# Quartered context products in the second layer of a two-layer cross-attention kernel

### Which function is being tuned?

```python
# first layer: 16 heads of 16, self attention, then cross attention, then an MLP
scores = einsum('bhqd,bhkd->bhqk', q, k) / sqrt(16)
scores = scores * mask - 10000.0 * (1.0 - mask)
ctx = merge_heads(einsum('bhqk,bhkd->bhqd', softmax(scores), v))
x = x + ctx @ w_o + b_o

# second layer: two cross attentions with 16 heads of 128 and one more key (bias_k, bias_v), then an MLP
qh = (layer_norm(x) @ wq + bq)            # 64 tokens of a sequence
kh = concatenate([c @ wk + bk, bias_k])   # 64 keys of the same sequence, and one
vh = concatenate([c @ wv + bv, bias_v])
weights = softmax(einsum('bqhk,bthk->bhqt', qh, kh) / sqrt(128))
ctx = einsum('bhqt,bthk->bqhk', weights, vh)
x = x + ctx @ wo + bo
```

### What was edited?

PV no longer multiplies by a block diagonal. Each of its matmuls of 128 keys x 128 columns x 128 tokens becomes four of 64 x 64 x 64: rows by sequence (b), columns by half of the head's 128 features (half). So a PV has 16 matmuls (32 instructions) in place of 4 (8 instructions). The results of the two row halves go to two PSUM banks, the former PT and C, now one tensor PT_C. Since the sequences of a tile are then read side by side from two banks, the context sequences, their masks and the context tokens of the first layer's cross attention are laid out in the order 0, 2, 1, 3. `blocks` and its memsets go; ScalarE copies the turned probabilities in one activation of 128x256 instead of two of 64x256. T writes into the scores' own bank, so S waits for the copy of T two steps before in place of the softmax. In the first layer's cross attention every tile of out0 now reads columns that both ctx0 steps write, and waits for both.

```diff
@@ -43,6 +43,7 @@
 SCALE0 = float(1.0 / np.sqrt(np.float32(HD0)))
 SCALE1 = float(1.0 / np.sqrt(np.float32(HD1)))
 DMA = 16
+ROW_ORDER = [t + NT * half for t in range(NT) for half in range(2)]
 HALVES = ((0, 0), (0, 1), (1, 0))
 
 UNIT = 1024
@@ -293,7 +294,7 @@
         kT_late = sb("kT_late", [P, KV_SLOTS - KV_EARLY, 2, B, KEYS])
         kT = [kT_early[:, n, :, :, :] for n in range(KV_EARLY)] + [kT_late[:, n, :, :, :] for n in range(KV_SLOTS - KV_EARLY)]
         v += [sb(f"v_{n}", [P, NT, 2 * HD1]) for n in range(KV_EARLY, KV_SLOTS)]
-        blocks = [sb(f"blocks_{n}", [P, 2, NT, P]) for n in range(2)]
+        turned_probs = [sb(f"turned_probs_{n}", [P, T]) for n in range(2)]
 
         with ExitStack() as mlps:
             gT = [sb(f"gT_{h}", [P, NF, T], F32R, scope=mlps) for h in ("hi", "lo")]
@@ -303,7 +304,8 @@
 
         fill_bank = [bank(f"fill_{n}") for n in range(FILL_BANKS)]
         S = [bank(f"S_{n}") for n in range(2)]
-        PT, C, acc = bank("PT"), bank("C"), bank("acc")
+        PT_C = ctx.enter_context(nc.psum_tensor("PT_C", [P, 2, BANK], F32))
+        PT, C, acc = PT_C[:, 0, :], PT_C[:, 1, :], bank("acc")
 
 
         x_loaded, small_loaded, late_small_loaded = sem("x_loaded"), sem("small_loaded"), sem("late_small_loaded")
@@ -315,7 +317,7 @@
         unit_loaded = [sem(f"unit_{n}_loaded") for n in range(STAGES)]
         set_up = signal("set_up", ["warm", "power", "eps"] + [st for st in STEPS["DVE"] if st in (("set_up",), ("V0", SELF))])
         set_up_by_pool = signal("set_up_by_pool", named("POOL", "bv", "mask", "bias_keys"))
-        zeros = signal("zeros", ["v0", "early keys", "late keys", "blocks"])
+        zeros = signal("zeros", ["v0", "early keys", "late keys"])
         unit_hi = signal("unit_hi", [st[1:] for st in named("ACT", "hi")])
         unit_lo = {by_dve: signal("unit_lo_by_dve" if by_dve else "unit_lo_by_pool", [st[1:] for st in named("DVE" if by_dve else "POOL", "lo")])
                    for by_dve in (True, False)}
@@ -405,9 +407,24 @@
             own = tile[:, 0:SEQ].unsqueeze(1).to_broadcast([P, 2, SEQ]) if w == SELF else by_seq(tile[:, SEQ + t * P:SEQ + (t + 1) * P])
             return own.unsqueeze(2).to_broadcast([P, 2, HEAD_GROUPS, SEQ])
 
-        def turned(tile, t):
-
-            return tile[:, :, t * P:(t + 1) * P].rearrange("p e (b q) -> p b e q", q=SEQ)
+        def turned(tile, w, t):
+
+            if w == SELF:
+                return tile[:, :, t * P:(t + 1) * P].rearrange("p e (b q) -> p b e q", q=SEQ)
+            return tile[:, :, :].rearrange("p e (b t q) -> p t b e q", b=2, q=SEQ)[:, t, :, :, :]
+
+        def context(b, odd, t):
+
+            first = odd * P + t * SEQ
+            return PT_C[:, b, first:first + SEQ]
+
+        def of_head(odd):
+
+            return PT_C[:, :, odd * P:(odd + 1) * P]
+
+        def by_row_half(tile, odd):
+
+            return tile[:, odd, :].rearrange("p (b n) -> p b n", b=2)
 
         def by_head(ap):
 
@@ -464,7 +481,7 @@
                         .then_inc(bv_stored, DMA)
                 elif kind == "bv_rel":
                     chunk = key[0]
-                    if chunk == 0:
+                    if st == named("SP", "bv_rel")[0]:
                         sp.wait_ge(bv_stored, DMA)
                     if chunk >= BV_SLOTS:
 
@@ -517,9 +534,6 @@
 
                     pool.wait_ge(x_added.sem, x_added.after((1, NT - 1)))
                     pool.memset(kT_late[:, :, :, :, SEQ], 0.0).then_inc(zeros.sem, 1)
-                    for n in range(2):
-                        last = pool.memset(blocks[n][:, :, :, :], 0.0)
-                    last.then_inc(zeros.sem, 1)
 
             pool.memset(v0[:, :, :, :], 0.0).then_inc(zeros.sem, 1)
             pool.memset(kT_early[:, :, :, :, SEQ], 0.0).then_inc(zeros.sem, 1)
@@ -580,7 +594,7 @@
                     act.activation(probsT[key[1] % 2][:, :], PT[:, :], ACT.Copy).then_inc(T_taken.sem, 1)
                 elif kind == "ctx0":
                     act.wait_ge(full.sem, full.after(st))
-                    act.activation(turned(ctxT[0][0], key[1]), by_head(filled(st)), ACT.Copy).then_inc(ctx_hi.sem, 1)
+                    act.activation(turned(ctxT[0][0], *key), by_head(filled(st)), ACT.Copy).then_inc(ctx_hi.sem, 1)
                 elif kind in ("K", "Q"):
                     g = key[0]
                     dst = kT[g % KV_SLOTS] if kind == "K" else q[g % Q_SLOTS]
@@ -600,18 +614,12 @@
                 elif kind == "T":
                     g = key[0]
                     act.wait_ge(T_full.sem, T_full.after(st))
-                    if g == 0:
-                        act.wait_ge(zeros.sem, zeros.after("blocks"))
-                    pt = PT[:, 0:T].rearrange("p (t e q) -> p t e q", e=2, q=SEQ)
-                    for b in range(2):
-                        part = slice(b * SEQ, (b + 1) * SEQ)
-                        last = act.activation(blocks[g % 2][part, :, :, part].rearrange("p e t q -> p t e q"), pt[part, :, :, :], ACT.Copy)
-                    last.then_inc(T_taken.sem, 1)
+                    act.activation(turned_probs[g % 2][:, :], s_bank(("S", g))[:, 0:T], ACT.Copy).then_inc(T_taken.sem, 1)
                 elif kind == "PV":
                     g = key[0]
                     act.wait_ge(C_full.sem, C_full.after(st))
                     for odd in range(2):
-                        act.activation(ctxT[g % CTX_SLOTS][0][:, odd, :], C[:, odd * T:(odd + 1) * T], ACT.Identity,
+                        act.activation(by_row_half(ctxT[g % CTX_SLOTS][0], odd), of_head(odd), ACT.Identity,
                                        bias=col("xv1", 2 * g + odd)).then_inc(ctx_hi.sem, 1)
                 elif kind == "up":
                     m, f = key
@@ -754,7 +762,7 @@
                                       ALU.mult).then_inc(heads_done.sem, 1)
                 elif kind == "ctx0":
                     dve.wait_ge(ctx_hi.sem, ctx_hi.after(st))
-                    dve.tensor_tensor(turned(ctxT[0][1], key[1]), by_head(filled(st)), turned(ctxT[0][0], key[1]).bitcast(F32), ALU.subtract)\
+                    dve.tensor_tensor(turned(ctxT[0][1], *key), by_head(filled(st)), turned(ctxT[0][0], *key).bitcast(F32), ALU.subtract)\
                         .then_inc(ctx_lo.sem, 1)
                 elif kind == "V":
                     g = key[0]
@@ -787,8 +795,8 @@
                     g = key[0]
                     for odd in range(2):
                         dve.wait_ge(ctx_hi.sem, ctx_hi.after(st + (1,)))
-                        dve.scalar_tensor_tensor(ctxT[g % CTX_SLOTS][1][:, odd, :], C[:, odd * T:(odd + 1) * T], col("xv1", 2 * g + odd),
-                                                 ctxT[g % CTX_SLOTS][0][:, odd, :].bitcast(F32), ALU.add, ALU.subtract).then_inc(ctx_lo.sem, 1)
+                        dve.scalar_tensor_tensor(by_row_half(ctxT[g % CTX_SLOTS][1], odd), of_head(odd), col("xv1", 2 * g + odd),
+                                                 by_row_half(ctxT[g % CTX_SLOTS][0], odd).bitcast(F32), ALU.add, ALU.subtract).then_inc(ctx_lo.sem, 1)
                 elif kind == "up":
                     m, f = key
                     for i in range(2):
@@ -946,7 +954,8 @@
                         pe.wait_ge(raised0.sem, raised0.after(("E0",) + SCORES[n - 2][1:]))
                     for b in range(2):
                         own = 2 * t + b
-                        last = pe.matmul(by_seq(s_bank(st)[:, b * T:(b + 1) * T]), q0[:, part, own, :, :].rearrange("p e q -> p (e q)"),
+                        last = pe.matmul(by_seq(s_bank(st)[:, b * T:(b + 1) * T]),
+                                         q0[:, part, own if w == SELF else ROW_ORDER[own], :, :].rearrange("p e q -> p (e q)"),
                                          k0[:, part, :, own * SEQ:(own + 1) * SEQ], start=True, stop=True)
                     last.then_inc(S_full.sem, 1)
                 elif kind == "T0":
@@ -986,10 +995,16 @@
                     u = ("self", "vo") if w == SELF else ("cross", "qo")
                     weights_wait(u, st)
                     acc_free(w - 1)
+
+                    def ctx_ready(h, w, t):
+
+                        of = [t] if w == SELF else range(NT)
+                        return max((ctx_hi, ctx_lo)[h].after(("ctx0", w, i)) for i in of)
+
                     for t in range(NT):
                         last = three_halves(pe, acc[:, t * D:(t + 1) * D], lambda h, j: ctxT[0][h][:, j, t * P:(t + 1) * P],
                                             lambda h, j: unit(u)[h][:, j * BANK + D:j * BANK + 2 * D], range(KD),
-                                            late=0, ready=lambda h, j: ((ctx_hi, ctx_lo)[h].sem, (ctx_hi, ctx_lo)[h].after(("ctx0", w, t))))
+                                            late=0, ready=lambda h, j: ((ctx_hi, ctx_lo)[h].sem, ctx_ready(h, w, t)))
                     last.then_inc(acc_full.sem, 1)
                 elif kind in ("K", "Q"):
                     g = key[0]
@@ -1012,13 +1027,13 @@
```

(22 more changed lines are left out.)

### What does the profiler show before the change?

How to read it: one execution, slowest core, us unless ns; L and a number is a source line. 1 busy time by engine, 2 the same in 40 slices (tenths; PEclk the granted TensorE clock), 3 DMA queues, 4 the chain that set the end, 5 groups by cost and what they waited for, 6 DMA issues and landing times.

```text
span 208.4 us, 4484 instructions; the slowest of 8 cores (204.0 to 208.4 us)
## 1 busy us (share of the span) xinstructions
PE 194.9 (93%) x1766; PEld 183.3 (88%) x1766; DVE 137.4 (66%) x309; ACT 133.5 (64%) x263; POOL 105.1 (50%) x65
## 2 busy tenths in 40 slices
PE   7699988999978899999999999999999999989894
PEld 7597868989777889988999999998999999979894
DVE  2579984778873988884855647359474656637781
ACT  2455662775778189547687978778467896761830
POOL 3318387196716937378035491387903448005820
PEclk9999996999999999999999999999999999999999
DMA  5988995801775174686301305963634120300001
GB/s 101 304 216 184 254 287 157 234 2 54 218 250 189 49 241 166 252 148 186 126 3 53 153 0 187 301 166 112 197 104 152 57 96 2 104 0 0 3 2 50
DMA packets 9813, 27.91 MB, mean 134 GB/s; under 512 B 1184, under 2 KB 2496, under 8 KB 9792
## 3 DMA queue, kind: packets, MB, share of 16 engines
q1 hardware_dynamic: 9792, 27.62, 45.5%
HBM read 27.09 MB, written 0.52 MB: 133 GB/s over the span
## 4 chain that ended last, share of the span: by engine, by line
PE 74%; DMA 9%; DVE 5%; POOL 4%; ACT 3%; SPq 1%; issue 1%; DVEq 0%; ACTq 0%
PE fill L242 42%; PE acc L242 14%; PE C L1044 7%; DMA rows_sb<-in_rows 5%; PE S L1023 4%; POOL ring_lo L492 3%; DMA stage<-in_w_units 3%; PE PT L1033 2%; DMA bv_scratch<-bv_raw 2%; PE PT L908 1%; PE S L949 1%; DVE ring_lo L662 1%; DVE v L766 1%; ACT kT_early L593 1%; PE PT L959 1%
## 5 line engine op out<-in xcount | busy, mean ns | idle before, releaser
L492 POOL TENSOR_TENSOR ring_lo<-stage,ring_hi 128x1024 fp32r<-128x1024 f32 (+1 forms) x38 | 91.6, 2425 | 61.6 <-ACT ring_hi L543 61.5
L543 ACT ACTIVATE ring_hi<-stage 128x1024 fp32r<-128x1024 f32 (+1 forms) x44 | 45.0, 1040 | 10.5 <-DMA stage<-in_w_units 9.7
L242 PE MATMUL fill<-hT_hi,ring_hi 128*128 128x256 f32 x108 | 31.8, 299 | 1.0 <-DVE hT_lo L686 0.6
L242 PE MATMUL fill<-hT_hi,ring_lo 128*128 128x256 f32 x108 | 30.0, 282 | 0.0
L242 PE MATMUL fill<-hT_lo,ring_hi 128*128 128x256 f32 x108 | 28.5, 282 | 0.0
L790 DVE SCALAR_TENSOR_TENSOR ctxT_lo<-C,small_sb,ctxT_hi 128x256 fp32r<-128x256 f32 x32 | 14.0, 478 | 17.8 <-ACT ctxT_hi L614 17.8
L242 PEld LDWEIGHTS fill<-hT_hi,ring_hi 128*128 128x128 f32 x108 | 20.5, 190 | 2.2 <-DVE hT_lo L686 0.9
L499 POOL TENSOR_TENSOR rstd<-mv,power 128x1 f32<-128x1 f32 x12 | 6.6, 554 | 27.7 <-DVE mv L646 27.5
L242 PEld LDWEIGHTS fill<-hT_hi,ring_lo 128*128 128x128 f32 x108 | 20.6, 191 | 0.0
L242 PE MATMUL fill<-c_hi,ring_hi 128*128 128x256 f32 x64 | 19.3, 302 | 1.1 <-DVE v L766 0.6
L242 PEld LDWEIGHTS fill<-hT_lo,ring_hi 128*128 128x128 f32 x108 | 19.8, 191 | 0.0
(11 more groups left out here) (130 smaller groups left out, 497.1 us busy)
## 6 DMA issues: line engine op xcount, KB each, us to landing
stage<-in_w_units SPq DMA_DIRECT2D x43, 512.0 KB, 5.0
bv_rel<-bv_scratch SPq DMA_DIRECT2D x8, 256.0 KB, 6.7
stage<-in_w_units SPq DMA_DIRECT2D x2, 256.0 KB, 5.5
rows_sb<-in_rows SPq DMA_DIRECT2D x1, 512.0 KB, 6.5
rows_sb<-in_rows SPq DMA_DIRECT2D x1, 384.0 KB, 10.5
x_sb<-in_x SPq DMA_DIRECT2D x1, 256.0 KB, 3.4
c_raw<-in_cT SPq DMA_DIRECT2D x1, 256.0 KB, 8.4
bv_scratch<-bv_raw SPq DMA_DIRECT2D x1, 256.0 KB, 3.4
```

The lines of the kernel that those rows point to most:

```text
L242: done = pe.matmul(out, weights(a, part), moving(b, part), start=(first and n == 0), stop=(last and n == len(products) - 1))
L492: pool.tensor_tensor(lo, whole, hi.bitcast(F32), ALU.subtract).then_inc(unit_lo[False].sem, 1)
L543: act.activation(hi, whole, ACT.Copy).then_inc(unit_hi.sem, 1)
```

### How long did it take before?

| | |
|---|---|
| median of 3 runs | 210.56 us (210.37 to 211.5) |
| the profiled execution | 210.2 us, span of its slowest core 208.4 us |
| spans of the 8 cores | 204.0 to 208.4 us |
| granted TensorE clock, all cores | 0.992 to 1.0 |
| TensorE matmul busy | 194.9 us (93%) |
| VectorE busy | 137.4 us (66%) |
| ScalarE busy | 133.5 us (64%) |
| GpSimd busy | 105.1 us (50%) |
| chain that ended last | PE 74%, of it fill L242 42%, acc L242 14%, C L1044 7% (PV), S L1023 4%, PT L1033 2% (T) |

### What happened to the run time?

Faster: a run takes 0.54% less time than it did.

The changed kernel takes 209.34 us (median of 19 runs) against 210.34 us of the kernel before (19 runs). The ratio is 0.9946, with a 95% interval from 0.9925 to 0.9966: 0.5% faster, 1.1 us, between 0.7 and 1.6 us. Two of the 19 runs of the changed kernel, at 229.3 and 229.7 us, are slow executions and stay out of the ratio. The profiled execution has a span of 206.7 us on its slowest core, core 4, against 208.4 us on core 1 before. The cores don't arrive at the second layer at the same time in any execution, so what follows compares stretches within a core.

A forecast was written before the change was run, and what follows sets the result against it. The prediction took TensorE to bound the second layer and summed 0 (PV length) + 2.4 (leaving quarters) + 0.7 (late wait) - 0.3 (shorter copy) = 2.8 us, giving 213.4 us, range 208.3 to 218.5 us.

The forecast's parts named there:

- That TensorE bounds the layer: Second layer, 104 to 140 us: TensorE busy all 36 us, ScalarE with 6.6 us to spare, so relieving ScalarE buys little.
- The length of a PV: PV on TensorE: 32 quarter instructions take 0.9 us, between 0.6 and 1.2 us, against 0.89 us before; no gain.
- a bound of the prediction: Quarters side by side at 19 ns an instruction: PV 0.6 us, 16 save 4.6 us, 208.7 us; chance of faster 0.32.
- The cost of leaving: Behind each PV, going from quarters to full-size products costs TensorE 0.15 us, 16 times, 2.4 us.
- The late wait of out0: First layer: six more matmuls of out0 wait for VectorE's late ctxT_lo, 6 x 0.12 = 0.7 us.
- The shorter copy of the turned probabilities: ScalarE's copy gets shorter; where TensorE does wait for it, this gives back about 0.3 us.

### Why was the prediction wrong: the price of a quarter product was read from rows that hold the cost of entering?

The prediction was 213.4 us, 2.8 us or 1.3% slower than the 210.56 us then known. The kernel became 0.5% faster. The measured 209.34 us lies inside the range of 208.3 to 218.5 us, but on the side that had 0.32 of the chances, close to the band within 0.5%, which had 0.14.

**The main cause of the outcome.** In the second layer TensorE sets the time, and a PV, the context products of a pair of heads, adds 0.62 us to its chain of waits in place of 0.89 us: 32 instructions on quarters of the array (64 rows and 64 columns) are shorter than the 8 on the whole of it that the block diagonal of before took. On leaving the quarters for full-size products, 0.20 us of these 0.27 us is lost again. The net is about 0.08 us at most PVs, and 0.24 us at the last PV but one, behind which TensorE waits for its results anyway. From the first PV to the last it is 79.5 to 79.6 us in place of 81.3 to 81.4 us. The first layer gives 0.8 us back: from its last ctxT_lo (VectorE's low half of the turned context) to the first PV it is 35.0 to 35.1 us in place of 34.2 to 34.3 us. 1.8 - 0.8 = 1.0 us, and the measured difference is 1.1 us (0.7 to 1.6 us). That leaving costs this, and entering too, was shown by one full-size product added to every PV. In its middle, so that a PV visits the quarters twice, the time from the first PV to the last was 88.4 us; at its end, with one visit, it was 83.0 us.

**That TensorE bounds the layer: right.** It was busy for 35.9 of the 36 us from 104 to 140 us. ScalarE lost 7 us of its 133.5 us, and the chain shows no gain from it.

**The length of a PV, forecast as unchanged at 0.9 us: wrong, and this is the step that failed.** The prediction put the change of a PV's length at nothing. It took 37 to 38 ns an instruction from visits of 16 instructions on column halves, took half of it, 19 ns, as the other bound, and went for the middle. A PV measured 0.62 us, 0.27 us less than before. The time of a visit is not proportional to its instructions. Visits of 16, 32 and 64 instructions on quarters (half a PV, a PV, and a PV with every product issued twice) took 0.39, 0.62 and 1.09 us: 0.16 us to enter, and 14.4 ns each. A visit of 16 to column halves, 0.61 us, read as 38 ns each, can hold such an entry too; that wasn't measured. With the entry taken out even as an estimate, (0.61 - 0.16) / 16 = 28 ns would have been the upper bound, and half of it, 14 ns, the lower. The middle of these two, 21 ns, gives 0.16 + 32 x 0.021 = 0.83 us, already below the block diagonal. It was a bound of the prediction, 0.6 us and 208.7 us for the whole, that came close.

**The cost of leaving, forecast as 0.15 us 16 times, 2.4 us: right in kind and nearly in size.** It is 0.20 us: six products behind a PV take 0.90 us and six elsewhere 0.70 us. (Where T, the transposes of the probabilities, follows, it is 0.15 us: 0.37 us in place of 0.22 us.) It is paid at 13 of the 16 PVs; behind the other three TensorE waits in any case, for the queries (q) or for ctxT_lo. That makes 2.6 us. The Trainium skill, "TensorEngine Tiling (Array Packing)", Key Properties, says that a change of the tiling mode, as against a change of tile, drains TensorE. The trace agrees in that each change costs time, 0.20 us out and 0.16 us in; that this is a drain, it doesn't show.

**The late wait of out0, the first layer's output projection, forecast as 0.7 us: right.** Eight products behind VectorE's late ctxT_lo take 1.21 us in place of two in 0.50 us. With this wait alone put into the kernel before, the stretch from there to the first PV grew from at most 34.3 us to at least 34.9 us on every core. The changed kernel has 0.1 us more: from the start of the transposes ahead of the first PV to the PV's first instruction it is 0.31 us in place of 0.22 us. Whether the wait also moves the kernel's time was too small to be told: the ratio was 1.0017, from 0.9989 to 1.0046.

**The shorter copy of the turned probabilities, forecast to give back 0.3 us: not seen.** No core's chain in the second layer, before or after, has the copy on it. The one place where the profile names it as what TensorE waited for is the weight loads of the last PV, which stand idle for 1.2 us before and 1.0 us after. There VectorE's ctxT_lo ends later than the copy, at 184.85 us against 184.79 us before and at 183.50 us against 183.21 us after, so it is ctxT_lo that releases the PV. A copy that is 0.4 us shorter moves nothing there.

**With the right term the sum would have been:** 16 x (0.62 - 0.89) + 13 x 0.20 + 0.7 = -1.0 us, against the measured 1.1 us less. That the two come so close is in part luck, since the sum takes each PV as fully on the chain. Where the scores (S) behind a PV wait for q, as at the first PV of each attention, they start only 0.20 and 0.09 us sooner behind the PV's start, and not 0.27 us.

**Why quarters, and in this order.** With the row halves alone, 16 instructions took 1.04 us, longer than the block diagonal. With quarters whose neighbours share their row half, 32 took 0.91 us, about as long as the block diagonal; only with the row half, and with it the PSUM bank, alternating did they take 0.62 us. So among the orders tried the gain needs the quarters and the alternation. Row half and bank changed together, so which of them matters isn't shown; alternating both with all 128 columns wasn't enough. The kernel with the shared row halves took 213.56 us and the one with row halves only 214.88 us, beside 209.69 us of the kernel before, one run each. The same page of the Trainium skill, in Key Properties, says that different tiles can load weights and multiply in parallel. For the quarters the trace agrees, with 14.4 ns an instruction; for two row halves with all their columns it doesn't, with 16 instructions in 1.04 us, and the measurement decides. What in TensorE makes this difference wasn't found.

### What carries over to other kernels?

Price work on parts of the array as entry + instructions x slope + exit. Read the slope from visits of two lengths: a short visit divided by its instructions overstates it, here by a factor of 1.7 (24 ns an instruction from the visit of 16, 14.4 ns as the slope). Since each visit cost 0.36 us here for going in and out, splitting a product pays by the number of visits, not by the number of products; work that already uses parts of the array is a candidate to stand right beside it, which wasn't tried here. A change of layout that lets one transfer serve two tiles can make the first consumer wait for the last producer, and this cost is found in quite another part of the kernel.

### What did the runs show of the hardware that I had not expected?

- Entering the quarters costs TensorE 0.16 us, and leaving them for full-size products 0.20 us. The 0.20 us was the same behind 16, 32 and 64 instructions, and behind products on row halves with all columns.
- Between these, products of 64 x 64 x 64 in float32 take 14.4 ns an instruction when neighbours lie in opposite row halves and write different banks. Reordered so that eight products in a row share their row half and bank, a visit of 32 instructions takes 0.91 us and not 0.62 us.
- Products on 64 rows and all 128 columns, alternating between the row halves and between two banks, take 1.04 us for 16 instructions. I had expected 0.3 to 0.45 us.
- Reading a 128x256 operand from two banks of PSUM costs ScalarE and VectorE nothing to speak of: 474 and 479 ns, against 472 and 478 ns from one bank.
